# Layers: the four mask matmuls of a batch ahead of one run of all eight heads' scores

## The edit

For each batch the mask is put into all four banks first; then the scores of heads 0 to 3 and of heads 4 to 7 follow one another. The signal to VectorE after each half stays where it was.

```diff
             def scores(l, t, b, kind):
                 pe.wait_ge(qT_kept, done(l, t, b))
                 pe.wait_ge(kT_kept, done(l, t, b))
+                for k in range(4):
+                    nc.tensor.matmul(psum[:, k, :], ident_bf[:], mask[:, kind, :], start=True, stop=True)
                 for half in range(2):
-                    for k in range(2):
-                        nc.tensor.matmul(psum[:, 2 * half + k, :], ident_bf[:], mask[:, kind, :], start=True, stop=True)
-
                     for h in range(4 * half, 4 * half + 4):
                         r = (h % 2) * DH
                         n = place(h)
```

## The program it belongs to

```python
def local_attention(q, k, v):
    ...
    sim = jnp.einsum('bhwid,bhwjd->bhwij', bq, bk)      # 128 queries x 256 keys for each head
    ...
    mask = (i < j) | (i > j + WINDOW) | (j == -1)
    sim = jnp.where(mask, -jnp.finfo(sim.dtype).max, sim)
    attn = jax.nn.softmax(sim, axis=-1)
    out = jnp.einsum('bhwij,bhwjd->bhwid', attn, bv)
```

## Baseline

| what | value |
|---|---|
| time, median of 3 runs | 2226.0 us (2221.61 to 2227.55) |
| span of the profiled execution | 2211.6 us |
| the profiled execution's own time | not listed for this kernel; the runs above are separate |
| TensorE matmuls busy | 2003.7 us (91%) |
| VectorE busy | 1372.8 us (62%) |
| ScalarE busy | 806.6 us (36%) |
| mean granted TensorE clock | 0.964 |

### Its profile

The page is one execution under the profiler, slowest core; times in us unless marked ns, Lnnn a source line. Parts: engine busy times, 40 slices in busy tenths (PEclk is TensorE's granted clock), DMA queues, the critical chain, the costliest instruction groups (busy, mean ns, idle before and its releaser), DMA issues.

```text
span 2211.6 us, 38572 instructions
## 1 busy us (share of the span) xinstructions
PE 2003.7 (91%) x14082; PEld 1729.5 (78%) x14146; DVE 1372.8 (62%) x2472; ACT 806.6 (36%) x1932; POOL 574.2 (26%) x527
## 2 busy tenths in 40 slices
PE   4999999976899999999999979899999999999996
PEld 4888888875688788878788767777778777788875
DVE  4788888874566655666656565565556565665542
ACT  1111111111344444444444434344444444444442
POOL 1333333332222222232222222222222232222210
PEclk8899999988899999999999999999999999999998
DMA  5000000002000000000000011100000000000000
GB/s 178 19 9 9 9 9 9 10 10 55 32 3 2 2 2 4 2 2 4 2 2 2 2 43 38 51 13 12 12 13 12 12 16 15 15 12 12 12 12 17
DMA packets 44371, 38.67 MB, mean 17 GB/s; under 512 B 10092, under 2 KB 42880, under 8 KB 44336
## 3 DMA queue, kind: packets, MB, share of 16 engines
q1 hardware_dynamic: 43248, 37.16, 5.5%
q10 hardware_dynamic: 1088, 1.05, 0.1%
HBM read 25.61 MB, written 8.39 MB: 15 GB/s over the span
## 4 chain that ended last, share of the span: by engine, by line
issue 58%; POOL 9%; PE 6%; DVE 1%; POOLq 1%; ACT 0%; SPq 0%; DMA 0%; DVEq 0%
POOL xst L1616 2%; POOL x L1645 2%; PE psum L1143 2%; POOL hT L1624 1%; PE psum L1067 1%; POOL hs L1636 1%; POOL rstd L1640 1%; PE psum L1153 1%; PE psum L1113 1%; POOL x L1651 1%; POOL rn L1628 1%; PE psum L1096 0%; PE psum L1126 0%; DMA qks<-in_k_scale 0%; PE psum L1103 0%
## 5 line engine op out<-in xcount | busy, mean ns | idle before, releaser
L1143 PE MATMUL psum<-h2T,w 128*114 128x256 f32 (+1 forms) x2304 | 292.4, 286 | 23.8 <-DVE h2T L1498 23.8
L1067 PE MATMUL psum<-wqkv,hT 128*128 128x512 f32 x1152 | 304.8, 410 | 8.8 <-DVE hT L1408 4.7
L1143 PEld LDWEIGHTS psum<-h2T,w 128*114 128x114 f32 (+1 forms) x2304 | 279.4, 179 | 31.4 <-DVE h2T L1498 31.4
L1640 POOL TENSOR_TENSOR rstd<-ve,mhalf 128x1 f32<-128x1 f32 x64 | 35.7, 557 | 998.4 <-DVE ve L1489 998.4
L1320 ACT ACTIVATE probs<-psum,nmax 128x256 f32<-128x256 f32 x512 | 237.9, 490 | 123.6 <-DVE nmax L1458 123.6
L1628 POOL TENSOR_TENSOR rn<-ss,mhalf 128x16 f32<-128x16 f32 x64 | 186.2, 2909 | 261.2 <-DVE ss L1439 261.2
L1067 PEld LDWEIGHTS psum<-wqkv,hT 128*128 128x128 f32 x1152 | 212.2, 191 | 51.5 <-DVE hT L1408 5.3
L1113 PEld LDWEIGHTS psum<-v,probsT 128*128 128x128 f32 x2048 | 240.3, 195 | 9.8 <-issue 7.1
L1113 PE MATMUL psum<-v,probsT 128*128 128x64 f32 x2048 | 240.0, 276 | 6.2 <-ACT probsT L1328 5.2
L1458 DVE TENSOR_REDUCE nmax<-psum 128x4 f32<-128x1024 f32 x128 | 156.6, 1224 | 65.1 <-PE psum L1096 65.1
L1299 ACT ACTIVATE sq<-psum 128x1024 f32<-128x1024 f32 x64 | 65.8, 1028 | 311.5 <-DVE t L1429 311.5
(11 more groups left out here) (146 smaller groups left out, 3331.6 us busy)
## 6 DMA issues: line engine op xcount, KB each, us to landing
raw<-in_wqkv SPq DMA_DIRECT2D x3, 1536.0 KB, 6.2
x<-in_x SPq DMA_DIRECT2D x32, 128.0 KB, 2.1
tab<-in_tables SPq DMA_DIRECT2D x2, 2048.0 KB, 10.8
x_scratch<-f_x SPq DMA_DIRECT2D x16, 256.0 KB, 2.1
x1t<-x_scratch SPq DMA_DIRECT2D x16, 256.0 KB, 4.9
out<-x SPq DMA_DIRECT2D x16, 256.0 KB, 2.2
hs<-x SPq DMA_DIRECT2D x64, 63.5 KB
raw<-in_w SPq DMA_DIRECT2D x2, 1364.0 KB, 9.5
```

The costliest lines, as they stand in the source:

```text
L1067: mm = nc.tensor.matmul(psum[:, bank, :], hT[:, b, a, c, 1 - c:1 - c + P], wqkv[:, m, c, j * INNER:(j + 1) * INNER], start=(n == 0), stop= ...
L1143: mm = nc.tensor.matmul(psum[0:n, UP_BANK[r], g * 256:(g + 1) * 256], w1[:, m, c, f0:f0 + n], h2T[:, a, c, :], start=(k == 0), stop=(k == 5))
```

## On the chip

New time over old: 1.0062, so slower.

| | before | after |
|---|---|---|
| time, median of 4 runs | 2225.1 us (2221.61 to 2227.55) | 2238.82 us (2237.25 to 2239.86) |
| span of the profiled execution | 2211.6 us | 2238.1 us (its own time 2239.86 us) |
| mean granted TensorE clock in it | 0.964 | 0.955 |

The change made the kernel slower: ratio 1.0062, 95% interval 1.0044 to 1.008, or 13.7 us by the medians. The two profiled spans lie 26.5 us apart. That is not the size of the change: the profiled execution of before had a higher mean clock (0.964) than any of the 33 runs of the same kernel that were timed later beside the experiments (0.951 to 0.962). The 14 of these runs that had the mean clock of the runs after (0.955 to 0.957) took 2222.71 to 2229.38 us, so the kernel after, at 2237.25 to 2239.86 us, is slower at the same clock too.

The account below looks back on a forecast made before the run. The prediction took TensorE's own line of instructions, nearly always at work in the layers, as the bound. 31 x 0.43 = +13 us, less some 2 us saved with b = 0, gave +11 us: 2237 us, between 2227 and 2244 us.

Parts of the forecast that it names:

- The delay of 0.43 us per step and that nothing gives it back: Batch 1's oT copy and each step's output projection start some 0.43 us later, never regained: 31 x 0.43 = +13 us.
- Only batch 1 pays: For b = 0 ScalarE has room while TensorE runs a projection; for b = 1 the oT copy has none.
- The gain of a saved turn between masks and scores: One mask-to-scores change fewer per batch, 0.05 to 0.1 us each; 3 to 6 us over 64 batches if all counted.
- some 2 us of the turns would be kept in batch 0: Turns saved with b = 0 take some 2 us off the cost; those of b = 1 are lost waiting for oT.
- the forecast of +11 us: Sum of +13 us from later projections, less some 2 us of turns saved with b = 0: 2237 us.
- The way to the other side: Tighter eight-head run: wait costs 6 us, b = 0 batches and the rest give 13, about 2219 us; no own chance stated.

## Review

### Why the prediction was right

**The main cause.** The new order ends the first four heads' scores 0.42 us later, because two more masks stand ahead of them. In batch 1 four exponentials and then the copy of oT on ScalarE follow from that end, and TensorE's output projection already waited for this copy in nearly every step. The projection starts 0.43 us later, the stretch from this batch's masks to the next step's grows by 0.46 us, and 31 steps x 0.46 us = 14.3 us; the medians differ by 13.7 us. With the copy made behind the first exponential and not the fourth, the projection did not wait for it, and the kernel with the new order took 2209.9 us against 2217.91 us with the old one. With one mask moved instead of two, the delay was 0.21 us, the stretch grew by 0.23 us, and the kernel took 2235.2 us, against 2225.92 us for the kernel before.

**The delay of 0.43 us per step and that nothing gives it back.** Right. The trace shows it at every link: maxima, first exponential, copy, weight load, next step's masks.

**Only batch 1 pays.** Right. With the new order in batch 0 alone the kernel took 2221.05 us, 0.9979 (0.9962 to 0.9997) of the time before. With it in batch 1 alone it took 2248.8 us, more than the change as a whole; part of that surplus is a lower granted clock in its first layer, and the rest stays open.

**The gain of a saved turn between masks and scores, put at 0.05 to 0.1 us per batch.** This is the step that was mis-sized: it is 0.30 us. The estimate looked only at the pair of masks and asked how much of its time was not the masks. Four masks in a row take 0.97 us up to the first score's weight load, against 2 x 0.54 us, so that part was nearly right (0.11 us). The other 0.20 us lies in the scores, which take 1.93 us in one run against 1.06 and 1.07 us in two. The masks use the whole 128-row array and the scores 64 rows of it, and weight loads stood idle 0.42 us ahead of each run of scores and 0.33 us behind it, 128 runs before and 64 after. The Trainium skill, "TensorEngine Tiling (Array Packing)", section "Key Properties", says that changing the tiling mode drains TensorE, and the trace agrees. The type changes there too (bf16 to f32), but the idle time behind the scores goes with the rows: it was 0.33 us whether bf16 masks or f32 transposes followed, and between 128-row f32 loads and the bf16 masks it was 0.06 us. What share the type has in the 0.42 us ahead of the scores, no run here shows.

**That some 2 us of the turns would be kept in batch 0.** Wrong. The steps in which the clock stayed up show none of it kept: 0.30 us gained, and 0.31 us more waiting for the normalised hn, whose chain runs over a DMA, VectorE and GpSimd and not over TensorE's scores. It is luck that the size of the turn did not matter: it was at least three times as large as estimated, but a wait that the prediction had not named took it all. Of the 3 us between the forecast of +11 us and the measured 13.7 us, 2 us are this term; the growth of 0.46 us in place of 0.43 us is 1 us more.

**The way to the other side (a run of eight heads so tight that the first half ends only 0.2 us later and each batch saves 0.2 us, 2219 us).** The first half ended 0.42 us later, not 0.2 us. The saving was real and larger, 0.30 us, but in each batch it lay in front of a wait whose end it did not bring forward, for hn in batch 0 and for oT in batch 1. Only without the wait for oT did it show, as 8.0 us, about that of batch 1 alone (31 x 0.27 us by the stretch).

### What to carry to other kernels

Before grouping like work to save switches, look at who waits for the first half: grouping delays the first result even when it brings the last one forward, and on an engine that works in strict order that delay is handed to everything queued behind it. A wait of 0.2 us on the weight loads alone, in every step, was here the sign that no slack was left. Time saved in front of a wait that another chain ends was worth nothing, so look for that chain first: here the copy of oT had to come forward before the grouping paid.

### What the runs showed of the hardware

A break between 128-row bf16 masks and 64-row f32 scores cost 0.30 us together with the way back, more than the 0.21 us of a further mask in a row (two add 0.43 us). Behind the scores, the idle time of the weight loads goes with the change of rows and not with that of the type. In the kernel before:

```profile
669.83 0.29 PEld L1143 LDWEIGHTS psum<-h2T,w 128*112 128x112 f32 x2
670.18 0.12 PEld L1091 LDWEIGHTS psum<-mask,ident_bf 128*128 128x128 bf16 x2
...
671.79 0.11 PEld L1091 LDWEIGHTS psum<-mask,ident_bf 128*128 128x128 bf16 x2 [0.33 <-issue]
...
673.39 0.42 PEld L1120 LDWEIGHTS psum<-ident,o 128*128 128x128 f32 x4 [0.33 <-issue]
```

From 128-row f32 loads to bf16 masks the gap is 0.06 us (670.12 to 670.18 us). Behind 64-row f32 scores it is 0.33 us, to bf16 masks (671.79 us) and to f32 transposes (673.39 us) alike.

TensorE's granted clock fell to its lower level (1.2 of 2.4 GHz) for part of many steps of one kernel and stayed up in others. In the kernel after, the end of a step that begins with the values' matmuls and holds a wait of 0.85 us for o ran at a mean of 1.00 in one step and 0.82 in another (same columns as in the windows above):

```profile
694.20:703.90 9.70, 8.79 (x64) 7.60 (x65) 7.15 (x13) 2.13 (x4) 5.98 (x5) 1.00 0.00 0
894.20:903.90 9.70, 8.79 (x56) 8.21 (x56) 6.12 (x12) 1.79 (x4) 4.99 (x5) 0.82 0.00 0
```

The second stretch holds fewer matmuls in the same time. The engine had done the same work in the same order before both. In this execution, once a step of the first layer had such a fall, so had each of the next eight, every 51.2 us; in the kernel before with the copy moved, two single steps of that layer had one. A step lost about 1.25 us by it, nine steps 11 us. The 20 runs of the unchanged kernel lay between 2217.56 us (mean clock 0.961) and 2232.05 us (0.953).
